# The expert stage of a small vision and text block: counts by a one-hot product, tokens found four experts ahead, 64-channel remainders on halves of the array

**Profile.** The page is one execution under the profiler, slowest core; times in us unless marked ns, Lnnn a source line. Parts: engine busy times, 40 slices in busy tenths (PEclk is TensorE's granted clock), DMA queues, the critical chain, the costliest instruction groups (busy, mean ns, idle before and its releaser), DMA issues. The chain is left out here.

```text
span 5806.8 us, 71026 instructions
## 1 busy us (share of the span) xinstructions
PE 4271.5 (74%) x19964; PEld 3364.6 (58%) x19964; DVE 3764.1 (65%) x6446; ACT 2051.7 (35%) x3874; POOL 3097.6 (53%) x1769
## 2 busy tenths in 40 slices
PE   3357777777777777777777777777788788778877
PEld 2335555555555555555555555545677777777777
DVE  2778777778878778777777877786333333333333
ACT  2544454444445444454444445543111111111110
POOL 0765555555556555555555555653255555555554
PEclk7578878888878888878888888889888888888888
DMA  3776666666666666666666666663255555555554
GB/s 89 187 170 172 159 149 156 163 153 166 159 149 161 160 161 157 157 149 156 165 159 157 159 150 161 169 156 90 73 126 126 128 123 128 125 120 128 128 126 105
DMA packets 331418, 837.85 MB, mean 144 GB/s; under 512 B 59152, under 2 KB 143572, under 8 KB 331208
## 3 DMA queue, kind: packets, MB, share of 16 engines
q1 hardware_dynamic: 279928, 764.79, 52.7%
q0 software_dynamic: 49152, 69.84, 6.6%
q10 hardware_dynamic: 2128, 1.26, 0.1%
HBM read 761.92 MB, written 73.75 MB: 144 GB/s over the span
## 5 line engine op out<-in xcount | busy, mean ns | idle before, releaser
L508 POOL TENSOR_TENSOR y<-y,state 128x972 f32<-128x972 f32 x448 | 1027.8, 2294 | 1218.2 <-DVE state L633 1215.3
L498 POOL TENSOR_TENSOR state<-du,b_wide 128x972 f32<-128x972 f32 x512 | 1163.5, 2273 | 356.4 <-DMA b_wide<-bc_rows 191.8
L628 DVE TENSOR_TENSOR_SCAN ps<-ps,state 128x972 f32<-128x972 f32 x512 | 1117.8, 2183 | 106.6 <-POOL state L498 60.6
L780 PE MATMUL ps<-x2f,ws_u 128*116 128x324 f32 x1024 | 503.6, 581 | 574.3 <-DVE ag L765 572.8
L1053 PE MATMUL e_ps<-xgt,w_up 96*116 96x192 f32 x4096 | 730.5, 332 | 24.0 <-DVE e_ag L1026 23.9
L795 PE MATMUL ps<-ws_d,inter 116*98 116x192 f32 (+1 forms) x3072 | 604.9, 360 | 153.4 <-DVE h L639 134.1
L530 ACT ACTIVATE ps<-delta,a_neg 128x648 f32<-128x648 f32 x512 | 410.6, 802 | 855.9 <-DVE state L633 787.3
L1053 PEld LDWEIGHTS e_ps<-xgt,w_up 96*116 96x116 f32 x4096 | 677.3, 183 | 28.4 <-DVE e_ag L1026 26.7
L795 PEld LDWEIGHTS ps<-ws_d,inter 116*98 116x98 f32 (+1 forms) x3072 | 554.8, 193 | 207.6 <-DVE h L639 149.8
L780 PEld LDWEIGHTS ps<-x2f,ws_u 128*116 128x116 f32 x1024 | 190.5, 222 | 763.1 <-DVE ag L765 754.4
L633 DVE TENSOR_TENSOR state<-ps,c_wide 128x972 f32<-128x972 f32 x512 | 596.1, 1164 | 27.0 <-DVE ch L730 9.9
(11 more groups left out here) (150 smaller groups left out, 6200.3 us busy)
## 6 DMA issues: line engine op xcount, KB each, us to landing
b_wide<-bc_rows SPq DMA_DIRECT2D x1024, 243.0 KB, 4.9
c_wide<-bc_rows SPq DMA_DIRECT2D x1024, 243.0 KB, 4.1
w_up<-in_we_up SPq DMA_DIRECT2D x128, 696.8 KB
w_down<-in_we_down SPq DMA_DIRECT2D x128, 348.0 KB
x_in<-in_x SPq DMA_DIRECT2D x32, 1176.0 KB, 8.0
soft<-bc_rows SPq DMA_DIRECT2D x64, 243.0 KB, 5.8
bc_rows<-bcv SPq DMA_DIRECT2D x192, 60.8 KB, 2.9
running_counts<-cnt SPq DMA_DIRECT2D x32, 324.0 KB, 3.8
```

The lines of the kernel that those rows point to most:

```text
L498: nc.gpsimd.tensor_tensor(b.state[n % 4][:], b.du[t.p][:], b.b_wide[n % 2][:], ALU.mult).then_inc(input_ready, 1)
L508: nc.gpsimd.tensor_tensor(y, y, b.state[n % 4][:], ALU.add).then_inc(y_added, 1)
L628: nc.vector.tensor_tensor_scan(s, s, b.state[k % 4][:].rearrange("p a t -> p (a t)"), 0.0, ALU.mult, ALU.add).then_inc(scan_done, 1)
L780: nc.tensor.matmul(to, weights[:, 0, cols], b.x2f[t.p][:, q, :], start=True, stop=False)
```

**Old kernel.**

| what | value |
| --- | --- |
| time, median of 3 (lowest to highest) | 5815.71 us (5800.55 to 5816.44) |
| the profiled execution's own time, and its span | 5808.81 us, 5806.8 us |
| TensorE busy (matmul) | 4271.5 us, 74% |
| VectorE busy | 3764.1 us, 65% |
| GpSimd busy | 3097.6 us, 53% |
| ScalarE busy | 2051.7 us, 35% |
| granted TensorE clock, mean of the span | 0.838 |

**Computes.**

```python
E, I, K, SCALE, CAP = 128, 464, 6, 2.5, 192
sig = jax.nn.sigmoid(x @ Wg.T)                 # x: (20736, 192)
topk_idx = jax.lax.top_k(sig + e_bias, K)[1]
topk_w = take_along_axis(sig, topk_idx); topk_w = topk_w / topk_w.sum(-1) * SCALE
pos = position of each (token, expert) pair in its expert's queue
token_buf, w_buf = the first CAP tokens of each expert, and their weights
xb = x[token_buf].reshape(E, CAP, H)
g, u = jnp.split(jnp.einsum('ech,ehf->ecf', xb, W_gate_up), 2, axis=-1)
yb = jnp.einsum('eci,eih->ech', jax.nn.silu(g) * u, W_down) * w_buf
routed = zeros.at[token_buf].add(yb)           # beside it: a shared expert
```

**Modification.** Phase 1 also stores the image of every slot (`slot_images`) and the gate's weights with one row per expert (`gate_rows`) in DRAM, and the row numbers go. In phase 2 the counts are no longer gathered: plain transfers load the expert's 64 rows of counts twice, onto partitions 0 to 63 and 64 to 127, and the images of its slots, broadcast; VectorE compares these with the partition's number (`one_hot`), and TensorE multiplies the one-hot matrix by the counts (`count`), one half of the slots on each half of the array. The gate's logit becomes a product and a sum on VectorE (`dot`). The 192 channels are cut into 128 and 64 instead of 96 and 96; the 64-channel rest of the gate half uses rows 0 to 63 of the array, that of the up half rows 64 to 127, and the work goes in two halves `h` of the hidden columns. Buffers of loads and tokens come in rings of four, token gathers run four turns ahead, and each engine has its own order of steps. The core of the diff, with the lines taken out left out (they stand in the kernel above):

```diff
+    dram_wg = nc.dram_tensor("gate_rows", (E, D), F32).ap()
+    dram_image = nc.dram_tensor("slot_images", (E, CAP), F32).ap()
...
+            sp.wait_ge(find_ready, 1)
+            sp.dma_start(dram_image, b.block_of[:]).then_inc(images_stored, 16)
+            sp.wait_ge(images_stored, 16)
...
+RING = 4
...
+EXPERT_ORDER = {
+    "sp": (("load_find", -7), ("load_up", -3), ("load_down", -3)),
+    "pool": (("scatter", 2), ("token", -4)),
+    "act": (("up", 0, 0), ("up", 0, 1), ("turn", -1), ("dot", -1)),
+    "dve": (("down", 2), ("token", -4), ("up", 0, 0), ("one_hot", -6), ("dot", -1), ("up", 0, 1), ("weigh", -1)),
+    "pe": (("up", 0, 0), ("down", 1, 0), ("turn", -1), ("up", 0, 1), ("down", 1, 1), ("count", -5)),
+}
...
+                    if kind == "load_find":
+                        wait(sp, hot_ready, t.v - RING + 1)
+                        wait(sp, count_full, t.v - RING + 1)
+                        sp.dma_start(slot_image[t.q][:], dram_image.rearrange("e (h s) -> e h s", h=2)[bass.ds(t.v, 1)].rearrange("o h s -> (o h) s").unsqueeze(1).broadcast_to([2, B, HALF])).then_inc(find_loaded[t.q], 16)
+                        counts = dram_cnt.rearrange("(e b) l -> e b l", e=E)[bass.ds(t.v, 1)].rearrange("o b l -> (o b) l")
+                        for h in range(2):
+                            sp.dma_start(image_cnt[t.q][B * h:B * h + B], counts).then_inc(find_loaded[t.q], 16)
+                    elif kind == "load_up":
+                        wait(sp, e_up_full, 2 * (t.v - RING + 1))
+                        up = a["we_up"][bass.ds(t.v, 1)].rearrange("o p c f -> p (o c) f")
+                        sp.dma_start(w_lo[t.q][0:96], up[:, 0, 0:2 * HID]).then_inc(up_loaded[t.q], 16)
+                        sp.dma_start(w_lo[t.q][96:128], up[0:32, 1, 0:2 * HID]).then_inc(up_loaded[t.q], 16)
+                        for h in range(2):
+                            sp.dma_start(w_hi[t.q][HI * h:HI * h + HI], up[32:96, 1, HID * h:HID * h + HID]).then_inc(up_loaded[t.q], 16)
+                        wait(sp, product_ready, t.v - RING + 1)
+                        sp.dma_start(w_gate[t.q][:], dram_wg[bass.ds(t.v, 1)].broadcast_to([HALF, D])).then_inc(gate_loaded[t.q], 16)
                     elif kind == "load_down":
...
+                        wait(sp, down_full, t.v - RING + 1)
+                        sp.dma_start(w_down[t.q][:], a["we_down"][bass.ds(t.v, 1)].rearrange("o p c f -> p (o c) f")).then_inc(down_loaded[t.q], 16)
...
+                    if kind == "token":
+                        pool.wait_ge(token_ready, t.v + 1)
+                        wait(pool, weight_ready, t.v - RING + 1)
+                        wait(pool, turn_full, t.v - RING + 1)
                         pool.sem_inc(waited, 1)
                         for q in range(2):
...
+                            nc.gpsimd.indirect_dma_start(xg[t.q][:, q, :], None, dram_x, bass.IndirectOffsetOnAxis(ap=gather_idx[t.q][:, q:q + 1], axis=0)).then_inc(x_gathered[t.q], 16)
                     elif kind == "scatter":
                         pool.wait_ge(scatter_ready, t.v + 1)
                         pool.wait_ge(yo_ready, t.v + 1)
                         before = t.plus(-1)
...
+                        wait(pool, added[before.p], 32 * before.pair_uses() + 32)
                         pool.sem_inc(waited, 1)
                         for q in range(2):
                             nc.gpsimd.indirect_dma_start(out, bass.IndirectOffsetOnAxis(ap=scatter_idx[t.p][:, q:q + 1], axis=0), yo[t.p][:, q, :], None, compute_op=ALU.add).then_inc(added[t.p], 16)
...
                     if kind == "turn":
                         act.wait_ge(turn_full, t.v + 1)
...
+                        wait(act, e_up_full, 2 * (t.v - 1))
+                        nc.scalar.activation(xgt[t.p][:, 0], turn_ps[:, 0:CAP], ACT.Copy)
+                        for h in range(2):
+                            ins = nc.scalar.activation(xgt[t.p][HI * h:HI * h + HI, 1], turn_ps[0:HI, CAP:2 * CAP], ACT.Copy)
+                        ins.then_inc(xgt_ready, 1)
+                    elif kind == "dot":
+                        act.wait_ge(logit_ready, t.v + 1)
                         wait(act, weight_ready, t.v)
...
+                        nc.scalar.activation(tw[:], logit[:], ACT.Tanh, scale=0.5).then_inc(tw_ready, 1)
+                    elif kind == "up":
+                        h = part[0]
+                        act.wait_ge(e_up_full, 2 * t.v + h + 1)
+                        wait(act, e_ag_ready, 2 * t.v + h - 1)
+                        nc.scalar.activation(th[h][:], g_ps, ACT.Tanh, scale=0.5).then_inc(e_th_ready, 1)
...
+                    if kind == "one_hot":
+                        dve.wait_ge(find_loaded[t.q], 48 * t.h + 48)
+                        wait(dve, count_full, t.v - 1)
+                        nc.vector.tensor_scalar(one_hot[t.p][:], slot_image[t.q][:], image[:, 0:1], None, ALU.is_equal).then_inc(hot_ready, 1)
                     elif kind == "token":
...
+                        dve.wait_ge(count_full, t.v + 1)
                         slots = tk[:, 0, :].unsqueeze(2).broadcast_to([HALF, 2, L])
...
+                        nc.vector.tensor_tensor(passed[:], count_ps, slots, ALU.is_le).then_inc(passed_ready, 1)
...
+                        nc.vector.tensor_tensor(gather_idx[t.q][:], tk[:, 1, :], tk[:, 2, :], ALU.add).then_inc(token_ready, 1)
+                    elif kind == "up":
+                        h = part[0]
+                        dve.wait_ge(e_th_ready, 2 * t.v + h + 1)
+                        wait(dve, e_inter_ready, 2 * t.v + h - 1)
+                        nc.vector.scalar_tensor_tensor(ag[h][:], th[h][:], 1.0, g_ps, ALU.add, ALU.mult).then_inc(e_ag_ready, 1)
+                        dve.wait_ge(e_ag_ready, 2 * t.v + h + 1)
+                        wait(dve, down_full, t.v - 1)
+                        nc.vector.tensor_tensor(inter[t.p][:, h], ag[h][:], u_ps, ALU.mult).then_inc(e_inter_ready, 1)
+                    elif kind == "dot":
+                        dve.wait_ge(x_gathered[t.q], 32 * t.h + 32)
+                        dve.wait_ge(gate_loaded[t.q], 16 * t.h + 16)
+                        wait(dve, logit_ready, t.v)
+                        nc.vector.tensor_tensor(product[:], xg[t.q][:, :, 0:D], w_gate[t.q][:].unsqueeze(1).broadcast_to([HALF, 2, D]), ALU.mult).then_inc(product_ready, 1)
+                        dve.wait_ge(product_ready, t.v + 1)
+                        wait(dve, tw_ready, t.v)
+                        nc.vector.tensor_reduce(logit[:], product[:], AX.X, ALU.add).then_inc(logit_ready, 1)
+                    elif kind == "weigh":
+                        dve.wait_ge(tw_ready, t.v + 1)
+                        wait(dve, yo_ready, t.v - RING + 1)
+                        nc.vector.scalar_tensor_tensor(weight[t.q][:], tw[:], 1.0, xg[t.q][:, :, D], ALU.add, ALU.mult).then_inc(weight_ready, 1)
...
             def body(i, todo):
...
+                for kind, lag, *part in todo:
                     t = i.plus(-lag)
...
+                    if kind == "count":
+                        pe.wait_ge(hot_ready, t.v + 1)
+                        wait(pe, passed_ready, t.v)
+                        for h in range(2):
+                            at = slice(B * h, B * h + B)
+                            mm = nc.tensor.matmul(count_ps[:, h], one_hot[t.p][at], image_cnt[t.q][at], start=True, stop=True)
+                        mm.then_inc(count_full, 1)
+                    elif kind == "turn":
+                        pe.wait_ge(x_gathered[t.q], 32 * t.h + 32)
                         wait(pe, xgt_ready, t.v)
...
+                        for q in range(2):
+                            x, at = xg[t.q][:, q], slice(HALF * q, HALF * q + HALF)
+                            nc.tensor.transpose(turn_ps[:, at], x[:, 0:LO], ident[0:HALF, 0:HALF])
+                            at = slice(CAP + HALF * q, CAP + HALF * q + HALF)
+                            mm = nc.tensor.transpose(turn_ps[0:HI, at], x[:, LO:D], ident[0:HALF, 0:HALF])
                         mm.then_inc(turn_full, 1)
...
+                    elif kind == "up":
+                        h = part[0]
+                        if h == 0:
+                            pe.wait_ge(xgt_ready, t.v + 1)
+                            pe.wait_ge(up_loaded[t.q], 64 * t.h + 64)
+                        wait(pe, e_inter_ready, 2 * t.v + h)
+                        for f in range(2):
+                            cols = slice(HC * (2 * h + f), HC * (2 * h + f) + HC)
+                            nc.tensor.matmul(g_ps[:, f], w_lo[t.q][:, cols], xgt[t.p][:, 0, :], start=True, stop=False)
+                            nc.tensor.matmul(u_ps[:, f], w_lo[t.q][:, HID + cols.start:HID + cols.stop], xgt[t.p][:, 0, :], start=True, stop=False)
+                        for f in range(2):
+                            cols = slice(HC * (2 * h + f), HC * (2 * h + f) + HC)
```

(172 more changed lines are left out.)

87 lines of the change are left out of this document (35 added, 52 removed).

**After the run.** Change in run time: -7.5%.

The changed kernel takes 5371.44 us (median of 4 runs, 5370.13 to 5378.39) against 5809.45 us before, a ratio of 0.9249 with a 95% interval of 0.9231 to 0.9267: 438 us less.

The account below looks back on a forecast made before the run. TensorE was taken to bound an expert's turn: 8.9 us plus 1.3 us for waits, 10.2 us. Saving 2.67 us in each of 128 turns, 340 us, less some 10 us of fill, gave 5,485 us, range 5,360 to 5,610.

Parts of the forecast that it names:

- the allowance for waits behind TensorE: Expert stage: 1.3 us a turn added for VectorE, partly in series with TensorE, and for scatters waiting on the scatter before.
- What set the time before: Expert stage: gathers of counts (6.41 us) and tokens (6.18 us) in a row, two buffers, set the 12.87 us turn.
- TensorE's work after: Expert stage: TensorE then bounds a turn, with 8.9 us of work at the good clock, against 10.3 us busy before.
- The count product: Expert stage, TensorE: multiplying one-hot by counts adds about 1 us a turn, scaled from 0.35 us per 192 columns.
- Which of the waits is left: Expert stage, GpSimd: two gathers go, but its two scatters of 1.5 us each still wait for the scatter before.
- Four turns ahead: Expert stage: the token gather starts four turns ahead, so it should not be waited for.
- The rival: Expert stage: nine smaller transfers a turn crowd the DMA engines, loads or scatter over 13 us, 5,860 us; slower 0.05.
- A longer fill: Fill of the expert stage: it takes longer and costs some 10 us.

**Why the prediction was right, and where it was short.**

The prediction said 5,485 us, with a range of 5,360 to 5,610 us; the measured 5371.44 us lies at its lower end. The direction and the mechanism held; 325 us less were forecast and 438 us came, and one term of its sum, the allowance for waits behind TensorE, makes up most of the difference.

- **What set the time before: right.** The forecast was that an expert's turn of 12.87 us was set by two gathers in a row, of counts and of tokens, with two buffers each, and not by TensorE, although TensorE was busy for 74% of the span. Taking 1.4 us a turn of up products out of the old kernel made it no faster (5887 us, 1.8% slower), while giving the old kernel rings of four and earlier gathers, and nothing else, brought it to 5528.52 us, a ratio of 0.957. VectorE's wait for counts, 370 us in 800 before, was gone in it.
- **The main cause, in numbers.** Finding the tokens earlier, so that nothing waits for the gathers, is 255 us of the 438. The other 183 us need the counts without a gather: the changed kernel with its counts gathered again takes 5543.05 us, a ratio of 0.956, the same as rings alone, so TensorE's shorter work pays nothing there. With one-hot counts but the 64-channel rests in series, where TensorE works 9.9 us in a turn (9.7 us with rings alone), the kernel takes 5476.43 us, a ratio of 0.947. That step of 0.010 is about 59 us of the 183, and it comes without shorter work for TensorE (the two kernels also differ in their order of steps); running the rests side by side brings the rest, to 0.925. With both, TensorE works 8.75 us of a turn of 9.30 us at a clock of 1.00 (before: 10.3 of 12.87 us at 0.89).
- **TensorE's work after: right.** 8.9 us a turn were forecast, 8.75 us were measured. The 64-channel rests run as full pairs: 0.9 us for the eight records of half a turn, against 1.55 us with the rests in series. The count product takes 0.79 us for an estimated 1 us.
- **The allowance for waits behind TensorE: too large.** The prediction added 1.3 us a turn for VectorE and the scatters; 0.55 us is what came (9.30 less 8.75 us). That step is most of the miss: of the 0.9 us a turn too much (10.2 forecast, 9.30 measured; 115 us in 128 turns) it is 0.75 us, 96 us in all, and TensorE's work is the other 0.15 us. VectorE was taken to be nearly as long as TensorE, 8 us with gaps, and partly in series with it; it is busy for 6.2 us, and the order of the steps puts the down product, the transposes and the count between the two up halves, so TensorE has other work while `e_inter` is made. TensorE's weight loads wait for it 100 us in 86 turns, 1.2 us a turn, but its matmuls stand only 39 us for it, 0.45 us a turn, which is most of the 0.55 us.
- **Which of the waits is left: named, but not sized.** The forecast said that scatters still wait for the scatter before. They now make up most of the chain of waits: 6.8 us of landing and 2.6 us of issue are about a turn. Without scatters the kernel takes 5319.87 us and a turn 8.99 us, so this costs 0.3 us a turn and not more: SyncE's issue of the plain loads is then the chain for the whole stretch, and TensorE is busy for 8.72 us of the 8.99.
- **Four turns ahead: not needed.** The forecast leaned on a lead of four turns for the token gather. With two turns the changed kernel takes 5365.13 us, no difference that the runs can measure.
- **The rival: did not come as a loss, but its loads are a limit close behind.** Nine smaller transfers a turn in place of two were to crowd the DMA engines until a turn takes over 13 us. The engines' busy share rose from 0.55 to 0.75 and what they moved from 126 to 178 GB/s, and the turn is 9.30 us. Still, VectorE waits 0.8 us a turn for the loaded counts (72.6 us in 86 turns), SyncE's issue of the plain loads is 17.6% of the chain of waits from 4300 to 5100 us, and SyncE itself waits for other engines only 7.3 us in these 800 us.
- **A longer fill: hardly.** 10 us were added for it; the first write of `e_inter` comes 1.0 us later than before.

What stays open: the kernels that gather counts (the old one, the old one with rings, the changed one with gathers) have pauses of several us each which the profile ends with "remote", 217 us of ScalarE's waits in 800 us in the last of these. Where counts come by plain loads there is one such wait or none. That they come from the gathers is a correlation; what TensorE or ScalarE stood for in them was not found.

**What to carry to other kernels.**

When an indirect fetch feeds the index of another indirect fetch, find both with enough turns of lead before working on the busiest engine: here a 74% busy TensorE was not the limit, and relieving it first would have paid nothing. Give the first fetch a form that needs no index (load the block of rows, pick by a one-hot product), even if it adds work to TensorE, when the pauses it removes are longer than the product. After that, price each remaining wait against the next engine's slack: the scatter chain of 9.4 us looks like the whole turn, but without the scatters a turn still takes 8.99 us, with SyncE's issue of the plain loads and TensorE's 8.72 us of work as the limits behind it.

**What the runs showed of the hardware.**

At a change between full-height products (96 to 128 rows) and half-height ones (64 rows) TensorE's weight load pauses for 0.24 us. In the changed kernel, 4300 to 5100 us (line, engine, what, count, then busy us, mean ns, idle before and its cause):

```profile
L1160 PEld LDWEIGHTS e_ps<-w_down,e_inter 116*96 116x96 f32 x1368 | 208.4, 162 | 41.6 <-issue 41.6
...
L1147 PEld LDWEIGHTS e_ps<-xgt,w_lo 128*116 128x116 f32 x688 | 118.8, 181 | 0.0
...
L1150 PEld LDWEIGHTS e_ps<-xgt,w_hi 64*116 64x116 f32 x686 | 103.8, 177 | 40.9 <-issue 40.9
...
L1127 PEld LDWEIGHTS e_ps<-image_cnt,one_hot 64*96 64x96 f32 x340 | 21.0, 158 | 21.4 <-issue 21.4
```

Each of these three steps follows one of another height and has it (41.6 us in two steps of each of 86 turns is 0.24 us, and so for the rests and the count), while the second full-height step in a row (L1147) has none; that is 1.2 us of pauses a turn. Not all of it is lost: the first down product starts 0.25 us after the last rest (4904.47 to 4904.72 us), where rests follow each other by 0.16 us, so about 0.1 us of the pause shows. At the sixth change of a turn, from the count to the next expert's up products, the wait for `e_inter` stands in its place. The Trainium skill, "TensorEngine Tiling (Array Packing)", section Key Properties, says that a change of the tiling mode drains TensorE; the trace agrees, with these pauses of 0.24 us. The same section says that tiles operate independently; the pairs that start together at 4903.88 us agree.

Less work for an engine that was not the limit went with a longer time in one run: with 1.4 us less of products a turn, the old kernel took 1.8% longer, at a granted clock of 0.83 in place of 0.88 from 4300 to 5100 us. Why was not found.
